# Expert rows counted in blocks of 128, and layer 1's tile table made inside the recurrence

**Profiler page.** How to read it: one execution, slowest core, us unless ns; L and a number is a source line. 1 busy time by engine, 2 the same in 40 slices (tenths; PEclk the granted TensorE clock), 3 DMA queues, 4 the chain that set the end, 5 groups by cost and what they waited for, 6 DMA issues and landing times.

```text
span 1003.6 us, 20649 instructions
## 1 busy us (share of the span) xinstructions
PE 865.5 (86%) x5592; PEld 787.5 (78%) x5592; DVE 674.4 (67%) x1791; ACT 494.9 (49%) x1115; POOL 527.7 (53%) x516
## 2 busy tenths in 40 slices
PE   5998995999997397799999999987999999999900
PEld 4878884989996296788888888876999999999900
DVE  7677684455553887899999999993444444444446
ACT  6577642767775472134444444433343444344456
POOL 2346462445555000588888888762454455455535
PEclk9899997999999555899999999999999999999955
DMA  6931014777773401011111111116777777776478
GB/s 173 388 127 39 23 59 134 205 206 210 213 211 99 168 1 43 16 52 49 51 49 49 50 48 40 35 53 197 209 206 213 212 213 204 217 210 200 141 226 286
DMA packets 153081, 138.68 MB, mean 138 GB/s; under 512 B 14383, under 2 KB 125709, under 8 KB 151757
## 3 DMA queue, kind: packets, MB, share of 16 engines
q1 hardware_dynamic: 139852, 110.94, 37.4%
q0 software_dynamic: 13184, 27.22, 8.0%
HBM read 90.80 MB, written 43.11 MB: 133 GB/s over the span
## 4 chain that ended last, share of the span: by engine, by line
PE 58%; DVE 18%; issue 8%; ACT 6%; DMA 5%; POOL 3%; SPq 1%; POOLq 1%; DVEq 1%; ACTq 0%; PEldq 0%
PE PS L667 19%; PE PS L655 18%; PE PS L717 5%; PE PS L738 3%; DVE ARENA L1641 3%; PE PS L557 2%; PE PS L646 2%; POOL disp L458 2%; DMA ARENA<-ybuf 2%; DVE XN L1682 2%; PE PS L739 2%; ACT XN_ROWS L822 2%; DMA ybuf<-ARENA,DST 2%; DVE B L1657 1%; PE PS L496 1%
## 5 line engine op out<-in xcount | busy, mean ns | idle before, releaser
L404 POOL DMA_INDIRECT ybuf<-ARENA,DST x220 | 211.5, 962 | 237.8 <-DVE ARENA L1559 125.6
L959 ACT ACTIVATE ARENA<-PS,ARENA 128x256 f32<-128x256 f32 x440 | 172.6, 475 | 170.8 <-PE PS L655 136.4
L655 PE MATMUL PS<-ARENA,XN 128*128 128x256 f32 x880 | 211.8, 384 | 8.1 <-DMA XN<-in_L_ffn_w 3.7
L667 PEld LDWEIGHTS PS<-XN,ARENA 128*128 128x128 f32 x1760 | 213.6, 192 | 5.7
L667 PE MATMUL PS<-XN,ARENA 128*128 128x128 f32 x1760 | 214.2, 275 | 0.0
L655 PEld LDWEIGHTS PS<-ARENA,XN 128*128 128x128 f32 x880 | 160.6, 193 | 28.0 <-issue 9.3
L738 PE MATMUL PS<-XN,TOEP 128*128 128x256 f32 x512 | 153.5, 382 | 1.5 <-POOL XN L1900 1.5
L1909 POOL DMA_INDIRECT disp<-XN_ROWS,POS x128 | 129.0, 1008 | 38.5 <-issue 38.0
L1900 POOL TENSOR_TENSOR XN<-ARENA 128x1024 f32<-128x1024 f32 x48 | 92.7, 1964 | 87.6 <-ACT ARENA L1032 86.9
L458 POOL DMA_INDIRECT disp<-XN_ROWS,POS x64 | 63.6, 994 | 84.0 <-DVE POS L1221 67.2
L739 PEld LDWEIGHTS PS<-XN,TOEP 128*128 128x128 f32 x512 | 97.4, 190 | 13.2
(11 more groups left out here) (240 smaller groups left out, 1379.0 us busy)
## 6 DMA issues: line engine op xcount, KB each, us to landing
XN<-in_L_ffn_w SPq DMA_DIRECT2D x142, 256.0 KB
XN<-in_L_ffn_W SPq DMA_DIRECT2D x78, 256.0 KB
ARENA<-disp SPq DMA_DIRECT2D x110, 130.0 KB, 2.4
disp<-XN SPq DMA_DIRECT2D x10, 1040.0 KB, 15.8
ARENA<-ybuf SPq DMA_DIRECT2D x32, 256.0 KB, 4.6
X<-in_L_attn_x SPq DMA_DIRECT2D x16, 256.0 KB, 4.5
ARENA<-ybuf SPq DMA_DIRECT2D x8, 512.0 KB, 5.1
ARENA<-XN_ROWS SPq DMA_DIRECT2D x16, 256.0 KB, 2.7
```

The costliest lines, as they stand in the source:

```text
L404: pool.indirect_dma_start(out=ybuf, out_offset=bass.IndirectOffsetOnAxis(ap=DST[:, q, h:h + 1], axis=0), in_=F_Y[q % 2][:, h, :], in_offse ...
L655: last = pe.matmul(PS[:, 2 + 2 * par + c // 2, (c % 2) * SLOT:(c % 2 + 1) * SLOT], F_W1[q][:, c * P:(c + 1) * P], F_X[par], start=True, st ...
L667: last = pe.matmul(PS[:, 6 + par, h * D:(h + 1) * D], F_H[par][:, c, h * P:(h + 1) * P], F_W2[q][:, c, :], start=(c == 0), stop=(c == FC - 1))
L959: last = nc.scalar.activation(F_H[par][:, c, :], PS[:, 2 + 2 * par + c // 2, (c % 2) * SLOT:(c % 2 + 1) * SLOT], func, bias=F_PAR[par][:, ...
```

**Old kernel.**

| what | value |
|---|---|
| time, median of 3 runs (lowest to highest) | 1002.41 us (999.73 to 1003.69) |
| profiled execution, its own time | 1005.39 us |
| its span in the profile | 1003.6 us |
| TensorE busy | 865.5 us (86%) |
| VectorE busy | 674.4 us (67%) |
| ScalarE busy | 494.9 us (49%) |
| GpSimd busy | 527.7 us (53%) |
| share of PE in the chain that ended last | 58%; VectorE 18% |

**Task.**

```python
xn = _layernorm(x)
s = linear_attention(xn)                        # layer 0
# experts of layer 0: the expert is argmax(xn @ centroids.T)
h = relu((normalised(row) * ln_g[e] + ln_b[e]) @ W1[e] + b1[e])
y = row + h @ W2[e] + b2[e]                     # D=128, F=512, E=8
x = x + s * silu(y)
xn = _layernorm(x)
s = rwkv_recurrence(xn)                         # layer 1, chunks of the sequence
topv, topi = top_k(xn @ gate_w + gate_b, 2); topw = softmax(topv)
y = sum_over_2(topw * (gelu(xn @ w1[e] + b1[e]) @ w2[e] + b2[e]))
x = x + s * silu(y)
```

**Patch.** Every expert gets as many full tiles of two blocks as its rows fill, and one block more where the rest asks for it, so rows are placed in blocks of 128. The tiles are 31 (63 in layer 1) of two blocks and then nine of one block, 71 (135) blocks in place of 78 (142). Full tiles come first; those left over when the full ones are dealt out, and the single blocks, are found by a second table that VectorE makes with small operations during tiles 1 to 4 of the expert stage. A one-block tile takes the same weight transfers, half the columns in the hidden products and half the result products. Layer 1's rows now need a row table (`TR`) too. Its first table moves from behind the recurrence to round 1 of it, and the first four tiles' weights are asked for ahead of the wait for the last scatter. The loop over tiles unrolls the first tiles up to 5 and the last eleven.

```diff
-TILES = tuple(TOK * c // SLOT + E - 1 for c in CHOICES)
+WHOLE = tuple(TOK * c // SLOT - 1 for c in CHOICES)
+SINGLES = E + 1
+TILES = tuple(n + SINGLES for n in WHOLE)
 MAXT = max(TILES)
 THR = TOK // SLOT
 ROW = D + 2
-NO_TOKEN = 2 * TOK
+NO_TOKEN = 2 * TOK + SINGLES * P
 FILL = 16
-FILLS = tuple(-(-t * SLOT // (P * FILL)) for t in TILES)
+FILL_ROWS = -(-(2 * WHOLE[1] + SINGLES + E) // FILL) * FILL * P
+FILLS = FILL_ROWS // (P * FILL)
...
+def blocks(la, t):
+
+    return 1 if isinstance(t, int) and t >= WHOLE[la] else HALVES
+
+
+def stored(la, t):
+
+    return 16 * sum(blocks(la, u) for u in range(t % 2, t + 1, 2))
+
+
+def stored_at(la, t, q, use, back):
+
+    if isinstance(t, int):
+        return stored(la, t - back)
+    return 16 * HALVES * (2 * use + q // 2 - back // 2 + 1)
...
-        def tile_rounds(eng, first, end, body):
-
-
-            start = first
-            while start < WB or (end - start) % WB:
+        def tile_rounds(eng, la, first, end, body):
+
+
+            start, stop = first, WHOLE[la] - 2
+            while start < WB + 1 or (stop - start) % WB:
                 body(start, start % WB, start // WB)
                 start += 1
-            rounds(eng, start, end - start, body, WB)
+            rounds(eng, start, stop - start, body, WB)
+            for t in range(stop, end):
+                body(t, t % WB, t // WB)
...
-            at = t if la else sp.value_load(TR[0:1, bass.ds(t, 1)], min_val=0, max_val=E * REGION_TILES + E - 1)
-            sp.dma_start(F_D[q], disp[la].rearrange("(t h p) d -> p (t h) d", h=HALVES, p=P)
-                         [:, bass.ds(at * HALVES, HALVES), :]).then_inc(rows_in[q], 16)
+            n = blocks(la, t)
+            at = sp.value_load(TR[0:1, bass.ds(t, 1)], min_val=0, max_val=disp[la].shape[0] // P - n)
+            sp.dma_start(F_D[q][:, 0:n, :], disp[la].rearrange("(t p) d -> p t d", p=P)
+                         [:, bass.ds(at, n), :]).then_inc(rows_in[q], 16)
...
+                if isinstance(t, int) and t == WHOLE[la]:
+                    hold(sp, singles_made, la + 1)
...
-                for h in range(HALVES):
+                for h in range(blocks(la, t)):
...
+                n = blocks(la, t) * P
                 for c in range(FC):
-                    last = pe.matmul(PS[:, 2 + 2 * par + c // 2, (c % 2) * SLOT:(c % 2 + 1) * SLOT],
-                                     F_W1[q][:, c * P:(c + 1) * P], F_X[par], start=True, stop=True)
+                    last = pe.matmul(PS[:, 2 + 2 * par + c // 2, (c % 2) * SLOT:(c % 2) * SLOT + n],
+                                     F_W1[q][:, c * P:(c + 1) * P], F_X[par][:, 0:n], start=True, stop=True)
...
-                par = q % 2
+                par, n = q % 2, blocks(la, t) * P
                 act.wait_ge(f.h_made, t + CREDIT + 1)
                 act.wait_ge(f.par_made, t + 1)
                 act.wait_ge(f.y_made, t + 1)
                 for c in range(FC):
                     last = nc.scalar.activation(
-                        F_H[par][:, c, :], PS[:, 2 + 2 * par + c // 2, (c % 2) * SLOT:(c % 2 + 1) * SLOT],
+                        F_H[par][:, c, 0:n], PS[:, 2 + 2 * par + c // 2, (c % 2) * SLOT:(c % 2) * SLOT + n],
...
-                nc.scalar.activation(F_Y[q % 2], F_Y[q % 2], ACT.Silu).then_inc(f.y_kept, 1)
+                y = F_Y[q % 2][:, 0:blocks(la, t), :]
+                nc.scalar.activation(y, y, ACT.Silu).then_inc(f.y_kept, 1)
...
-                step(v.tensor_tensor(D_TH, D_ALL.unsqueeze(2).to_broadcast([P, E, THR]),
-                                     ITHR[:].unsqueeze(1).to_broadcast([P, E, THR]), ALU.is_gt))
-                step(v.tensor_reduce(CNT[:, 1, :], D_TH, AX.X, ALU.add))
+                step(v.tensor_tensor(D_TH.rearrange("p e k n -> p e (k n)"),
+                                     D_ALL.unsqueeze(2).to_broadcast([P, E, 2 * THR]),
+                                     ITHR[:].rearrange("p k n -> p (k n)").unsqueeze(1).to_broadcast([P, E, 2 * THR]),
+                                     ALU.is_gt))
+                step(v.tensor_reduce(CNT[:, 0:2, :].rearrange("p k e -> p e k"), D_TH, AX.X, ALU.add))
                 step(v.tensor_tensor_scan(CNT[:, 2, :], ONES[:, 0:E], CNT[:, 1, :], 0.0, ALU.mult, ALU.add))
-                step(v.tensor_scalar(CNT[:, 3, :], CNT[:, 1, :], -1.0, float(REGION_TILES), ALU.mult, ALU.add))
+                v.tensor_tensor(CNT[:, 4, :], CNT[:, 0, :], CNT[:, 1, :], ALU.subtract)
+                step(v.tensor_scalar(CNT[:, 3, :], CNT[:, 1, :], -2.0, float(REGION_BLOCKS), ALU.mult, ALU.add))
...
-                step(v.tensor_tensor(R_TT, ITILE[:].unsqueeze(2).to_broadcast([P, MAXT, E]),
-                                     CNT[:, 2, :].unsqueeze(1).to_broadcast([P, MAXT, E]), ALU.is_ge))
-                step(v.tensor_reduce(TEF[:], R_TT, AX.X, ALU.add))
-                step(v.tensor_scalar(TEF[:], TEF[:], float(E - 1), None, ALU.min))
-                v.tensor_copy(TE[:], TEF[:]).then_inc(tiles_made, 1)
+                n, tef = WHOLE[1], TEF[:, 0:WHOLE[1]]
+                v.tensor_tensor(CNT[:, 4, :], CNT[:, 0, :], CNT[:, 1, :], ALU.subtract)
+                step(v.tensor_tensor_scan(CNT[:, 2, :], RONE[:, 0:E], CNT[:, 1, :], 0.0, ALU.mult, ALU.add))
+                step(v.tensor_tensor(R_TT, ITILE[:, 0:n].unsqueeze(2).to_broadcast([P, n, E]),
+                                     CNT[:, 2, :].unsqueeze(1).to_broadcast([P, n, E]), ALU.is_ge))
+                step(v.tensor_reduce(tef, R_TT, AX.X, ALU.add))
+                step(v.tensor_scalar(tef, tef, float(E - 1), None, ALU.min))
+                v.tensor_copy(TE[:, 0:n], tef)
+                step(v.tensor_tensor(R_TT, R_TT, CNT[:, 4, :].unsqueeze(1).to_broadcast([P, n, E]), ALU.mult))
+                step(v.tensor_reduce(R_TR, R_TT, AX.X, ALU.add))
+                step(v.scalar_tensor_tensor(out=R_TR, in0=ITILE[:, 0:n], scalar=2.0, in1=R_TR, op0=ALU.mult, op1=ALU.add))
+                v.tensor_copy(TR[:, 0:n], R_TR).then_inc(tiles_made, 1)
...
+            def ends():
+
+                base = 2.0 * WHOLE[la]
+                v.memset(H_CF[:, 0:1], 0.0)
+                v.memset(H_CO[:, 0:1], 0.0)
+                v.memset(H_EXPERT, 1.0)
+                v.tensor_copy(H_CF[:, 1:E + 1], CNT[:, 2, :])
+                table(v.tensor_tensor_scan(H_CO[:, 1:E + 1], ONES[:, 0:E], CNT[:, 4, :], 0.0, ALU.mult, ALU.add))
+                v.memset(H_EXPERT[:, E:E + 1], float(-E))
+                v.tensor_scalar(H_END[:, 0:E], H_CF[:, 1:E + 1], 2.0, -base, ALU.mult, ALU.add)
+                table(v.tensor_scalar(H_BEGIN, H_CF[:, E:E + 1], 2.0, base, ALU.mult, ALU.max))
+                table(v.tensor_scalar(H_END[:, E:2 * E + 1], H_CO, H_BEGIN, -base, ALU.add, ALU.add))
+
+            def rows_of():
+
+                if la:
+                    v.tensor_copy(H_AT[:, 0:E + 1], H_CO)
+                    v.tensor_copy(H_AT[:, 2 * E + 1:], H_CO[:, E:E + 1])
+                    table(v.tensor_scalar(H_AT[:, E + 1:2 * E + 1], H_CF[:, 1:E + 1], 2.0, H_BEGIN, ALU.mult, ALU.subtract))
+                    return
+                table(v.tensor_scalar(H_ROW, ITILE[:, 0:E + 1], float(REGION_BLOCKS), None, ALU.mult))
+                v.scalar_tensor_tensor(out=H_AT[:, 0:E + 1], in0=H_CF, scalar=-2.0, in1=H_ROW, op0=ALU.mult, op1=ALU.add)
+                v.scalar_tensor_tensor(out=H_AT[:, 2 * E + 1:], in0=H_CF[:, E:E + 1], scalar=-2.0, in1=H_ROW[:, E:E + 1],
+                                       op0=ALU.mult, op1=ALU.add)
+                table(v.scalar_tensor_tensor(out=H_STEP[:, 0:E], in0=CNT[:, 1, :], scalar=2.0, in1=H_ROW[:, 0:E],
+                                             op0=ALU.mult, op1=ALU.add))
+                table(v.scalar_tensor_tensor(out=H_AT[:, E + 1:2 * E + 1], in0=H_STEP[:, 0:E], scalar=H_BEGIN,
+                                             in1=H_CO[:, 0:E], op0=ALU.subtract, op1=ALU.subtract))
+
+            def past():
+
+                v.tensor_tensor(H_STEP, H_AT[:, 1:], H_AT[:, 0:2 * E + 1], ALU.subtract)
+                wide = lambda ap: ap.unsqueeze(1).to_broadcast([P, SINGLES, 2 * E + 1])
+                table(v.tensor_tensor(H_PAST, ITILE[:, 0:SINGLES].unsqueeze(2).to_broadcast([P, SINGLES, 2 * E + 1]),
+                                      wide(H_END), ALU.is_ge))
+                table(v.tensor_tensor(H_PART, H_PAST, wide(H_EXPERT), ALU.mult))
+                v.tensor_reduce(TEF[:, WHOLE[la]:TILES[la]], H_PART, AX.X, ALU.add)
+                table(v.tensor_tensor(H_PAST, H_PAST, wide(H_STEP), ALU.mult))
+
+            def singles():
+
+                tef = TEF[:, WHOLE[la]:TILES[la]]
+                v.tensor_reduce(H_PART[:, 0, 0:SINGLES], H_PAST, AX.X, ALU.add)
+                table(v.tensor_scalar(tef, tef, float(E - 1), None, ALU.min))
+                v.tensor_copy(TE[:, WHOLE[la]:TILES[la]], tef)
+                table(v.scalar_tensor_tensor(out=H_PART[:, 1, 0:SINGLES], in0=ITILE[:, 0:SINGLES], scalar=2.0 * WHOLE[la],
```

(78 more changed lines are left out.)

55 lines of the change are left out of this document (32 added, 23 removed).

**After the run.** Change in run time: -0.68%.

| what | before | changed |
|---|---|---|
| time, median of 6 runs each | 1003.91 us | 996.76 us |
| lowest to highest | 999.73 to 1006.67 us | 994.67 to 999.09 us |
| ratio, 95% interval | | 0.9932 [0.9910, 0.9954] |
| profiled execution, its own time | 1005.39 us | 997.4 us |
| its span in the profile | 1003.6 us | 995.1 us |

What follows compares the result with a forecast made beforehand. TensorE was taken to set the pace where the change acts. Savings of 15.4 us in both layers and 3.7 us before layer 1's experts, 19.1 less 7, gave 12 us; leaning on the ramp, 988 us, range 977 to 998.

Steps and rivals of the forecast that it cites:

- Eight full tiles out, 29.8 us a layer: Both expert stages: eight full tiles of 3.73 us each leave each layer, 29.8 us.
- Nine one-block tiles at 2.6 us each, and 1.3 us at the end: Both expert stages: nine small tiles cost 23.4 us, saving 6.4 us a layer; one last scatter instead of two saves 1.3 us.
- 1 us a stage for the small table: Both expert stages: small table operations cost 2 us in all.
- 4 us for the table in round 1: Recurrence, round 1: making layer 1's table early costs 4 us of VectorE work.
- 1 us for the longer counts: A cost of 1 us for the longer counts, set against the savings.
- 3.7 us saved between recurrence and experts: Between recurrence and layer 1's experts: early table and weights bring the first hidden matmul from 681.05 to near 677.3 us.
- I lean on the ramp gaining a little more: Last step of the sum: the ramp gains a little more than its term, as the bias table also loads earlier; 988 us.

**Why the prediction was right in its direction and wrong in its size.**

The forecast was 988 us, a gain of 14 us; the gain is 7.15 us. The time lies in the range given, near its upper edge, but the size of the effect is half. The path was right: TensorE sets the pace of the full tiles, and the weight transfers, named for the small ones, are part of what holds those. Three steps failed. The last step of the sum added 2.4 us to its own 12 us with no row for it; the table made early was priced at its length on VectorE (4 us) and cost 6.1 us, as TensorE lost clock behind it; and the two expert stages gave 10.4 us where 13.4 were forecast.

- **Main cause of the gain.** It has two halves of about equal size. Blocks of 128 with layer 1's table and requests left behind the recurrence measured 999.96 us, ratio 0.9962; the move alone in the kernel before measured 1000.72 us, ratio 0.9966. The blocks save 5.8 and 4.6 us in the two expert stages: eight full tiles of 3.73 us (29.8 us) give way to nine that cost 2.7 us each (24 us).
- **Eight full tiles out, 29.8 us a layer.** Right. Full tiles that wait for nothing still take 3.73 us.
- **Nine one-block tiles at 2.6 us each, and 1.3 us at the end.** Nearly right. The nine last intervals between hidden products take 27.37 and 27.01 us, but the stage's end behind the last hidden product shrinks by 4.2 and 4.1 us, since the last results are half as large. With the forecast's 1.3 us set apart, that is (27.37 - 4.2 + 1.3) / 9 = 2.7 us a tile, 1.9 us more than forecast for both layers. What was named as the bound, the weight transfers that a small tile does not halve, is part of it: with a quarter of the weights the kernel took 989.34 us, ratio 0.9875 against 0.9932. What was not named is SyncE, whose two table reads and three requests took 2.8 us a tile even then. With the reads made ahead and the weights whole, the intervals did not fall either.
- **1 us a stage for the small table.** Right where it can be told. VectorE makes it during tiles 1 to 4. In layer 1 the first eleven full tiles run 4.7 us over 3.73 us each, where the kernel before with the move alone ran 3.6 us over. In layer 0 they run 3.4 against 2.8 us, but other kernels with the same code there measured 2.0 to 2.4 us.
- **Nothing for the later full tiles of layer 1.** A term that is missing. Behind the first eleven tiles the full tiles run 3.1 us over, where those of the kernel before ran 0.8 us over. VectorE waits there for an earlier result's scatter to land, 17.1 us in 27 waits, and the chain that ended last goes through three such scatters of 3.8 to 4.0 us. The kernel before had no such wait and the move alone 0.2 us of it; three other kernels with the blocks had 13.5 to 14.8 us of it and ran 1.6 to 1.9 us over. So the wait comes with the blocks, and the later full tiles there cost 0.8 to 2.3 us more. That the wait makes up all of this was not tested, nor was it shown why the scatter lands too late.
- **4 us for the table in round 1.** This is a step that failed. The operations cost 3.90 us, as forecast, but TensorE stood idle for 4.77 us meanwhile, its granted clock fell to 0.82 over the next round, and 2.15 us more went there. In four pieces, with a gap of 2.03 us, the clock stayed at 1.00 and the recurrence took 258.1 in place of 260.0 us. The Trainium skill, page "TensorE: Matmul & The Clock Gate", Part 1, says that activity releases the throttle and that the clock has two levels; the trace agrees, with 5.03 us and 2.94 us for the same 24 products. The prediction spoke of the clock only for the one-block tiles, where it stayed at 0.94 and 1.00.
- **1 us for the longer counts.** It can't be told. The first two intervals of the recurrence took 34.7 to 36.0 us in kernels with the blocks and the table not yet begun, 34.6 us before and 33.9 us in the kernel before with the move alone.
- **3.7 us saved between recurrence and experts.** Nearly right against the kernel before (3.0 us by the round's start), but it was the wrong comparison. The blocks need a table of rows in layer 1 that the old kernel did not have. Left behind the recurrence, it made the first hidden product 6.3 us later than before. So the early table is not a small extra of this change: against the changed kernel with the move undone it brings the product 9.4 us forward and costs some 5 us of recurrence.
- **"I lean on the ramp gaining a little more": 12 us became 14.** The ramp is that same stretch between recurrence and experts. This is the largest single miss. No row had it. The sum's own 12 us off 1002.41 us gave 990 us; the ramp gained 0.7 us less than its term, not more.

Added up in the traces: the expert stages fell short by 3.0 us (1.9 us on the small tiles, 2.3 us on the later full tiles of layer 1, less 1.1 us that earlier weights gave its first tiles), the recurrence cost 1.5 us more, the ramp gave 0.7 us less, the added allowance of 2.4 us did not come, and 1.6 us ahead of layer 0's experts came unforecast. The last is luck as far as is known: it has no cause that was shown, and that stretch differed by up to 3.5 us between profiles of kernels with the same code there.

What stays open: why the scatters land later in layer 1's full tiles with the blocks (SyncE now reads a row number for each of them, which was not tried apart), and how far the small tiles would fall with both the transfers and SyncE's loop eased. One profile of each kernel stands behind the differences of a stage, and the nine last intervals varied from 26.9 to 29.5 us in layer 0 and from 26.5 to 29.1 us in layer 1 between kernels with the same code there.

**What to carry to other kernels.**

Halving a tile halves only what scales with it. Before trading padded tiles for small ones, list what each small tile still pays in full (here 512 KB of weights, SyncE's two table reads and three requests, VectorE's fixed operations, a scatter) and take the largest as its pace: 2.7 us here, where TensorE's work alone would be 1.87 us. Work that is moved into a stage bound by another engine is paid for there, and if it comes in one lump it may cost the tensor clock too; the same ten operations in four pieces cost 2 us less. And whoever moves a table earlier should compare with the kernel that needs that table late, not with the old kernel that had a smaller one.

**What the runs showed of the hardware.**

- A gap of 4.77 us in TensorE brought its granted clock down for part of the next round (0.82 over 19.27 us); gaps of 2.03 and 2.84 us at the same place did not (1.00).
- VectorE's copy of 128 columns takes 0.29 us where 256 columns take 0.42 us, and ScalarE's activation 0.36 us where 256 columns take 0.475 us, so half the width saved less than a third. The Trainium skill, page "VectorE: DVE Perf Modes", section on the TRN2 errata, says of operations that read SBUF that a fixed latency is paid between instructions and that many small tiles pay it each time. These two read PSUM, so no run here tests that statement, but their times too have a part that does not shrink with the width.
- Two table reads and three requests for a tile take SyncE 2.78 to 2.85 us when it waits for nothing, whether its two weight requests are for 256 KB or 64 KB each (2.83 and 2.78 us in layer 1).
- Requests made by one queue have an order that costs: with eight weight requests ahead of them the first rows were asked for 7.6 us after the table was ready (669.07 to 676.67 us), with the rows first 0.9 us after it (672.65 to 673.58 us).
- Four more table reads for each tile on SyncE put its row requests 5.2 to 5.4 us apart and slowed a stage whose tiles take 3.73 us.
- A scatter of results took 3.8 to 4.0 us to land in layer 1's full tiles at 209 GB/s where the chain passed through it, and VectorE waited for one in 27 of 47 tiles there.
